# Moving the split of the streamed weights from ScalarE and VectorE to GpSimd, in a two-layer gated cross-attention kernel

## The chip, the cores and the metric

The kernel runs on one core of one Trainium2 chip. The time is that of the core's program, in microseconds (us) on the device. The kernel before takes 1228.4 us (median of 3 runs, 1228.24 to 1231.16).

The engines have these names in the profile: PE is TensorE (PEld its weight loads), DVE is VectorE, ACT is ScalarE, POOL is GpSimd, SP is SyncE, whose queue issues the transfers here.

## The reference

Two layers run over 1024 rows of 512 values (8 batches of 128). Each has a cross-attention and a feed-forward part, and each part is added to x through a tanh gate.

```python
x = x + tanh(g_xattn[0]) * L0_xattn(layernorm(x), ctx, Wq, Wk, Wv, Wo, q_norm_w, k_norm_w)  # 32 heads of 128, 8 kv heads, RMS norm of q and k
x = x + tanh(g_ffn[0])   * L0_ffn(layernorm(x), A, B, Wr, br)          # 8 experts of rank 16, softmax router
x = x + tanh(g_xattn[1]) * L1_xattn(layernorm(x), ctx, Wq, Wk, Wv, Wo) # 16 heads of 96, 4 kv heads
x = x + tanh(g_ffn[1])   * L1_ffn(layernorm(x), W_gate, W_up, W_down)  # silu(gate) * up, 1792 wide
# attention: keys and values from concat(context, latents), 256 rows per batch
# kv = concat([ctx, latents]); q = latents @ Wq; k = kv @ Wk; v = kv @ Wv
# out = softmax(q k^T * scale) v @ Wo
```

## The kernel before

Matrix products are done in float16 with a high and a low half of every operand: hi = f16(s * raw), lo = f16(s * raw - hi), where s is a scale that keeps the values in range. A product is three matmuls, hi*hi, hi*lo and lo*hi (`mm3`, lines 478 to 480). Both halves of each weight are made on the chip.

The attention is cut into 12 groups of 4 query heads with one kv head: groups 0 to 7 are the first layer (64 steps), 8 to 11 the second (32 steps). A group is run over the 8 batches, one batch in a step, so there are 96 steps. Step n, at place b = n mod 8 of its group g = n div 8, is a software pipeline. TensorE does the k and v projection of step T = n + 3 (`kv_proj`), the scores of step S = n + 1, the q projection of T, the output projection of step n - 1 (`project`) and the product of probabilities and values of step n (`values`), in this order. The order on each engine is the order of the code in its `step(n)`; waits are on counting semaphores.

What the other engines do in a step, in this order:

- ScalarE: high half of the attention output; squares of k for its norm (`k_squares`, tile junk); v; exponentials; q and its squares; high half of the probabilities (tile pieces); squares of raw weights, from which the scales come.
- VectorE: low half of the attention output (tile oT); row maxima; v; `k_rows_scaled` (tile kn, line 1107), which needs the factor kr from GpSimd; row sums; q; low half of the probabilities (pieces); the sum into x (`y_add`); the statistics of a layer norm (moments) in some steps.
- GpSimd: the layer norm's rstd where there is one; `k_norm` (tiles kvar, kr, lines 1417 and 1403), from the squares of k; in places 5, 0 and 3 the new scales of kv, q and o weights (`kv_scale`, `q_scale`, `o_scale`); `k_pieces` (tile k_rows, lines 1427 and 1429), which needs kn; `norm_rstd` of the next x tile in steps 0 to 2; `q_norm` (tiles qvar, rq), whose result is used two steps later.

Buffers around the change: the projections of k and v have one PSUM bank (7), so `kv_proj` of the next step waits until `k_rows_scaled` has written kn. Raw weights of the next group lie in one buffer each (raw_q, raw_kv, raw_o); the halves in two (wq, wkv, wo, by g mod 2).

Raw weights become halves in blocks of 128x512 (in the second layer 128x384 for q and kv). `weight_chunks(n)` lists the blocks of a step: the q blocks of group g + 1 at places 1 to 4, the o blocks of g + 1 at places 4 to 7 (three in the second layer), the k and the v block of g + 2 at places 6 and 7. So places 1, 2, 3 and 5 have one block, 4, 6 and 7 two, 0 none. In the first group step 0 has four o blocks, step 1 one, step 2 two, step 3 one and step 4 three. In all these are 110 blocks. In the kernel before, the last lines of ScalarE's step make the high half (`weight_hi`), and the last of VectorE's step the low half (`weight_low`).

GpSimd has a function `split` of three instructions a block (lines 1487, 1488 and 1490): hi = raw * s, raw = raw * s in place, lo = raw - hi. Before, it serves only the adapter's weights (tiles lw and lb) in steps 22 and 23.

Of the kernel before, what the change touches and what calls it, by code (L numbers as in the profile page):

```python
# [102 lines left out]
def build(nc, a):  # L103
    with ExitStack() as ctx:
# [658 lines left out]
        def _(act):  # L763
# [114 lines left out]
            def weight_hi(kind, g, j):  # L878
                if kind == "q":
                    act.wait_ge(scale_q, g + 1)  # L880
                    sl = q_cols(g, j)
                    copy(wq[g % 2][0][:, sl], raw_q[:, sl], group_pair(s_q, g)[:, 0:1]).then_inc(wq_hi, 1)
                elif kind == "kv":
                    act.wait_ge(scale_kv, 2 * g + 2)
                    copy(kv_part(wkv[g % 2][0], g, j), kv_part(raw_kv, g, j), group_pair((s_k, s_v)[j], g)[:, 0:1]
                         ).then_inc(wkv_hi, 1)
# [4 lines left out]

            def step(n):
# [42 lines left out]
                for chunk in weight_chunks(n):  # L935
                    weight_hi(*chunk)
# [7 lines left out]
            for k in range(KC):  # L944
                weight_hi("q", 0, k)
            for j in range(2):
                weight_hi("kv", 0, j)
# [68 lines left out]
        def _(dve):  # L1016
# [175 lines left out]
            def weight_low(kind, g, j):  # L1192
                if kind == "q":
                    dve.wait_ge(wq_hi, KC * g + j + 1)
                    sl = q_cols(g, j)
                    scaled_low(wq[g % 2][1][:, sl], raw_q[:, sl], group_pair(s_q, g)[:, 0:1], wq[g % 2][0][:, sl]
                               ).then_inc(wq_done, 1)
                elif kind == "kv":
                    dve.wait_ge(wkv_hi, 2 * g + j + 1)
                    scaled_low(kv_part(wkv[g % 2][1], g, j), kv_part(raw_kv, g, j), group_pair((s_k, s_v)[j], g)[:, 0:1],  # L1200
                               kv_part(wkv[g % 2][0], g, j)).then_inc(wkv_done, 1)
                else:
                    dve.wait_ge(wo_hi, o_blocks(g) + j + 1)
# [4 lines left out]
            def step(n):
# [53 lines left out]
                for chunk in weight_chunks(n):  # L1262
                    weight_low(*chunk)
# [383 lines left out]
```

## Time and profile before

| | |
|---|---|
| median of 3 runs | 1228.4 us |
| the profiled execution's own time | 1228.4 us |
| its span, first to last instruction | 1226.6 us |
| mean granted TensorE clock | 0.98 |
| PE busy | 1150.2 us, 94% |
| DVE busy | 857.8 us, 70% |
| ACT busy | 827.2 us, 67% |
| POOL busy | 342.7 us, 28% |

Step 1 of the main loop begins near 55 us, the steps of the first layer end near 700 us, those of the second near 1035 us; the feed-forward part of the second layer follows. In 40 slices of 30.7 us PE is at nine tenths or more from the fourth slice to the twenty-second, at seven or eight tenths in the three after that.

In the rows below, times of a timeline are the start in us from the first instruction and the length in us, then engine, line, operation, output<-inputs and shape; a bracket at the end is how long the engine had been idle and what ended it. A row with x4 is four instructions merged, from the first start to the last end.

### The profile page before, as it was taken

What the parts mean: (1) busy time and instruction counts of PE and PEld (TensorE: products, weight loads), DVE (VectorE), ACT (ScalarE), POOL (GpSimd) and SP (SyncE); (2) the same over time, 40 slices, a digit from 0 to 9 for tenths busy, and PEclk for the clock granted to TensorE, in tenths of its full rate; (3) what the DMA queues carried; (4) which work ended last, traced back from release to release, by engine and by line L of the source; (5) the groups of instructions that cost most, each with busy time, mean ns of one, the idle gap of its engine ahead of it and who ended that gap; (6) DMA issues with size and microseconds to landing.
All of it is one profiled execution on the core that took longest, in us unless ns stands there. A gap on an engine that the chain in (4) does not pass through costs nothing.

```text
span 1226.6 us, 22830 instructions
## 1 busy us (share of the span) xinstructions
PE 1150.2 (94%) x7263; PEld 725.8 (59%) x7263; DVE 857.8 (70%) x2083; ACT 827.2 (67%) x2709; POOL 342.7 (28%) x636
## 2 busy tenths in 40 slices
PE   7689999999999999999999877998999979799998
PEld 5455666665666666666666555565666746355554
DVE  5687777766777677677777877886888867743434
ACT  7778888887888788888887644566777755422221
POOL 4543333335543333333333322121111111000000
PEclk9899999999999999999999989999999989999999
DMA  7634556546645545555555422469756594200000
GB/s 240 143 95 107 126 120 140 120 105 113 125 108 125 126 114 118 126 141 120 103 107 118 86 74 52 93 110 275 155 132 144 120 163 104 57 2 1 35 1 35
DMA packets 391256, 134.32 MB, mean 110 GB/s; under 512 B 365408, under 2 KB 375904, under 8 KB 391136
## 3 DMA queue, kind: packets, MB, share of 16 engines
q1 hardware_dynamic: 389280, 129.19, 47.2%
q0 software_dynamic: 1856, 3.67, 1.4%
q8 instruction: 58, 0.95, 0.3%
q14 instruction: 62, 0.51, 0.2%
HBM read 39.21 MB, written 2.10 MB: 34 GB/s over the span
## 4 chain that ended last, share of the span: by engine, by line
PE 69%; DVE 9%; ACT 8%; DMA 4%; issue 4%; POOL 3%; SPq 2%; DVEq 0%; POOLq 0%; ACTq 0%
PE bank L478 19%; PE bank L479 19%; PE bank L480 19%; PE bank L686 8%; PE bank L705 4%; ACT probs L850 4%; DVE mx L1123 2%; DVE pieces L1021 1%; POOL rstd L1403 1%; DMA turned<-pieces 1%; SPq L393 1%; ACT pieces L765 1%; DMA raw_q<-in_wq_a 1%; DVE stats L1032 1%; DVE xT_lo L1018 1%
## 5 line engine op out<-in xcount | busy, mean ns | idle before, releaser
L765 ACT ACTIVATE pieces<-probs,rs 128x256 f16<-128x256 f32 x384 | 164.9, 520 | 11.6 <-DVE rs L1138 8.2
L1021 DVE SCALAR_TENSOR_TENSOR pieces<-probs,rs,pieces 128x256 f16<-128x256 f32 x384 | 162.1, 483 | 7.9 <-ACT pieces L765 7.7
L850 ACT ACTIVATE probs<-bank,nb,rq 128x256 f32<-128x256 f32 x256 | 140.9, 560 | 39.0 <-DVE nb L1128 39.0
L1123 DVE TENSOR_REDUCE mx<-bank 128x2 f32<-128x512 f32 x192 | 131.4, 684 | 49.6 <-PE bank L480 49.0
L768 ACT ACTIVATE junk<-bank 128x128 bf16<-128x128 f32 x384 | 101.4, 283 | 69.3 <-PE bank L480 69.3
L478 PE MATMUL bank<-wo_hi,oT 128*128 128x512 f16 x352 | 137.5, 391 | 3.0 <-issue 2.5
L478 PE MATMUL bank<-wq,xT_hi 128*128 128x512 f16 (+1 forms) x384 | 139.8, 364 | 0.0
L479 PE MATMUL bank<-wq,xT_hi 128*128 128x512 f16 (+1 forms) x384 | 139.4, 363 | 0.0
L480 PE MATMUL bank<-wq,xT_lo 128*128 128x512 f16 (+1 forms) x384 | 139.2, 363 | 0.0
L479 PE MATMUL bank<-wo_lo,oT 128*128 128x512 f16 x352 | 137.1, 389 | 0.0
L480 PE MATMUL bank<-wo_hi,oT 128*128 128x512 f16 x352 | 136.4, 388 | 0.0
L1021 DVE SCALAR_TENSOR_TENSOR q_rows<-bank,q_rows 128x512 f16<-128x512 f32 (+1 forms) x96 | 61.2, 638 | 92.9 <-ACT junk L768 84.3
L478 PE MATMUL bank<-wkv,cT_hi 128*128 128x256 f16 (+1 forms) x384 | 102.3, 266 | 10.1 <-DVE cT_lo L1021 9.3
L1427 POOL CAST k_rows<-kn 128x256 f16<-128x256 f32 (+1 forms) x96 | 36.5, 380 | 260.1 <-DVE kn L1110 170.3
L478 PE MATMUL bank<-k_half,q_half 128*128 128x256 f16 (+1 forms) x384 | 104.6, 272 | 1.2 <-DMA k_half<-k_rows 1.2
L480 PE MATMUL bank<-k_half,q_half 128*128 128x256 f16 (+1 forms) x384 | 104.6, 272 | 0.0
L479 PE MATMUL bank<-k_half,q_half 128*128 128x256 f16 (+1 forms) x384 | 104.5, 272 | 0.0
L478 PE MATMUL bank<-wkv,xT_hi 128*128 128x256 f16 (+1 forms) x384 | 102.5, 267 | 0.0
L479 PE MATMUL bank<-wkv,xT_hi 128*128 128x256 f16 (+1 forms) x384 | 102.4, 267 | 0.0
L480 PE MATMUL bank<-wkv,xT_lo 128*128 128x256 f16 (+1 forms) x384 | 102.4, 267 | 0.0
L480 PE MATMUL bank<-wkv,cT_lo 128*128 128x256 f16 (+1 forms) x384 | 102.2, 266 | 0.0
L479 PE MATMUL bank<-wkv,cT_hi 128*128 128x256 f16 (+1 forms) x384 | 102.2, 266 | 0.0
(189 smaller groups left out, 2784.4 us busy)
## 6 DMA issues: line engine op xcount, KB each, us to landing
raw_o<-in_wo_a SPq DMA_DIRECT2D x8, 1024.0 KB, 6.5
raw_q<-in_wq_a SPq DMA_DIRECT2D x7, 1024.0 KB, 6.1
raw_kv<-in_wkv_a SPq DMA_DIRECT2D x8, 512.0 KB, 3.8
turned<-pieces SPq DMA_TRANSPOSE x192, 2.8
raw_q<-in_wq_c SPq DMA_DIRECT2D x4, 768.0 KB, 5.3
raw_o<-in_wo_c SPq DMA_DIRECT2D x4, 768.0 KB, 5.3
down_rest<-in_down_t POOLq DMA_DIRECT2D x2, 1024.0 KB, 10.0
ff_in<-in_gate_t SPq DMA_DIRECT2D x1, 1792.0 KB, 7.5
```

The costliest lines, as they stand in the source:

```text
L393: sp.dma_start_transpose(turned_in[:, n % 2, i], halves[:, i, :]).then_inc(pturned[i], 16)
L478: pe.matmul(out, w[0], m[0], start=start, stop=False)
L479: pe.matmul(out, w[0], m[1], start=False, stop=False)
L480: return pe.matmul(out, w[1], m[0], start=False, stop=stop)
L686: last = pe.matmul(out[:, :], w[:, k, m * P:(m + 1) * P], xT[i][:, k, toks], start=k == 0 and i == 0, stop=k == KC - 1 and i == 1)
L705: last = pe.matmul(bank[t][:, :], hT[n % 2][i][:, t * P:(t + 1) * P], down_w(m), start=m == 0 and i == 0, stop=m == MT - 1 and i == 1)
L765: return act.activation(out, in_, ACT.Copy, scale=scale)
L768: return act.activation(out, in_, ACT.Square, scale=scale, accum_out=total)
L850: act.activation(probs[:, h, :], bank[h // 2][:, (h % 2) * KV:(h % 2 + 1) * KV], ACT.Exp, bias=nb[:, h:h + 1], scale=scale, accum_out=sums ...
L1021: return dve.scalar_tensor_tensor(out, in_, scale, hi, ALU.mult, ALU.subtract)
L1123: dve.tensor_reduce(mx[:, pr], chunks(bank[i][:, :], 2), AX.X, ALU.max, negate=True).then_inc(mx_done, 1)
L1427: pool.tensor_copy(k_piece[:, 0, :, 0:L.hd], rows).then_inc(khi_done, 1)
```

## The change

The blocks of all 110 entries of `weight_chunks` are made by GpSimd: `weight_chunk` calls `split`, right behind `k_pieces` in GpSimd's step and ahead of `norm_rstd` of the next x tile and of `q_norm`. `weight_hi` and `weight_low` are gone from ScalarE's and VectorE's step. The six blocks of group 0 that are made before the loop (q and kv) stay on ScalarE and VectorE. The waits are of the same kind: TensorE and the queue wait for the same counts of wq_done, wkv_done and wo_done.

```diff
-            def weight_hi(kind, g, j):                         # ScalarE
-                if kind == "q":
-                    act.wait_ge(scale_q, g + 1)
-                    sl = q_cols(g, j)
-                    copy(wq[g % 2][0][:, sl], raw_q[:, sl], group_pair(s_q, g)[:, 0:1]).then_inc(wq_hi, 1)
...
             def step(n):                                       # ScalarE
...
-                for chunk in weight_chunks(n):
-                    weight_hi(*chunk)
...
-            def weight_low(kind, g, j):                        # VectorE
-                if kind == "q":
-                    dve.wait_ge(wq_hi, KC * g + j + 1)
-                    sl = q_cols(g, j)
-                    scaled_low(wq[g % 2][1][:, sl], raw_q[:, sl], group_pair(s_q, g)[:, 0:1], wq[g % 2][0][:, sl]
-                               ).then_inc(wq_done, 1)
...
-                for chunk in weight_chunks(n):
-                    weight_low(*chunk)
...
             def split(raw, out, s, scaled, count, done):       # GpSimd, as before
                 hi, lo = out
                 pool.tensor_scalar(hi, raw, s, None, ALU.mult)
                 pool.tensor_scalar(raw, raw, s, None, ALU.mult).then_inc(scaled, 1)
                 pool.wait_ge(scaled, count)
                 pool.tensor_tensor(lo, raw, hi, ALU.subtract).then_inc(done, 1)
+
+            def weight_chunk(kind, g, j):
+                if kind == "q":
+                    if g >= 2:
+                        pool.wait_ge(q_done, NT * (g - 1))
+                    sl = q_cols(g, j)
+                    split(raw_q[:, sl], [w[:, sl] for w in wq[g % 2]], group_pair(s_q, g)[:, 0:1],
+                          wq_scaled, KC * (g - 1) + j + 1, wq_done)
...
                 if T < N:
                     k_pieces(T)
+                for chunk in weight_chunks(n):
+                    weight_chunk(*chunk)
                 if n == 22:
                     for j, s in enumerate((s_l, s_r)):
                         split(lora_part(raw_lw, j), [lora_part(w, j) for w in lw], s[:, 0:1], lw_scaled, j + 1, lw_done)
```

GpSimd's order in an ordinary step of the first layer, before: `k_norm`, `k_pieces`, `q_norm`, and the next step's `k_norm`.

```order
L1417 TENSOR_TENSOR kvar<-ksum,ek 128x2
L1403 TENSOR_TENSOR kr<-kvar,half_neg 128x2
L1427 CAST k_rows<-kn 128x256
L1429 TENSOR_TENSOR k_rows<-kn,k_rows 128x256
L1438 TENSOR_SCALAR qvar<-qsum,eq,rqc 128x4
L1403 TENSOR_TENSOR rq<-qvar,half_neg 128x4
```

The same place in step 6 (place 6: the k block of group 2 and an o block of group 1), now; the lines have moved by 16 to 20.

```order
L1397 TENSOR_TENSOR kvar<-ksum,ek 128x2
L1383 TENSOR_TENSOR kr<-kvar,half_neg 128x2
L1407 CAST k_rows<-kn 128x256
L1409 TENSOR_TENSOR k_rows<-kn,k_rows 128x256
L1471 TENSOR_SCALAR wkv<-raw_kv,s_k 128x4x128
L1472 TENSOR_SCALAR raw_kv<-raw_kv,s_k 128x4x128
L1474 TENSOR_TENSOR wkv<-raw_kv,wkv 128x4x128
L1471 TENSOR_SCALAR wo_hi<-raw_o,s_o 128x512
L1472 TENSOR_SCALAR raw_o<-raw_o,s_o 128x512
L1474 TENSOR_TENSOR wo_lo<-raw_o,wo_hi 128x512
L1418 TENSOR_SCALAR qvar<-qsum,eq,rqc 128x4
L1383 TENSOR_TENSOR rq<-qvar,half_neg 128x4
```

Six instructions now stand between `k_pieces` and `q_norm`, and so ahead of the next step's `k_norm`.

VectorE's order at the end of step 2 and the start of step 3, before.

```order
L1021 SCALAR_TENSOR_TENSOR pieces<-probs,rs,pieces 128x2x128 x4
L1158 SCALAR_TENSOR_TENSOR x<-bank,ty,x 128x512
L1032 BN_STATS stats<-x 128x6
L1034 BN_AGGR moments<-stats 128x2
L1042 TENSOR_SCALAR xn<-x,moments,rstd 128x512
L1021 SCALAR_TENSOR_TENSOR wkv<-raw_kv,s_v,wkv 128x4x128
L1021 SCALAR_TENSOR_TENSOR wq<-raw_q,s_q,wq 128x512
L1021 SCALAR_TENSOR_TENSOR oT<-bank,oT 128x512
```

And now.

```order
L1009 SCALAR_TENSOR_TENSOR pieces<-probs,rs,pieces 128x2x128 x4
L1146 SCALAR_TENSOR_TENSOR x<-bank,ty,x 128x512
L1020 BN_STATS stats<-x 128x6
L1022 BN_AGGR moments<-stats 128x2
L1030 TENSOR_SCALAR xn<-x,moments,rstd 128x512
L1009 SCALAR_TENSOR_TENSOR oT<-bank,oT 128x512
```

The two low halves that stood between xn and oT are gone; xn still needs rstd, which GpSimd now makes behind its blocks.

## Rows read from the trace of the kernel before

**Rows 1.** Windows: from:to, length, then busy time of PE, PEld, DVE, ACT, POOL; clock; DMA.

```profile
107.00:280.00 173.00, 173.00 (x1116) 108.18 (x1115) 124.00 (x308) 144.02 (x514) 61.73 (x113) 1.00 0.52 121
280.00:320.00 40.00, 37.85 (x234) 22.25 (x232) 28.64 (x71) 31.08 (x114) 29.37 (x43) 1.00 0.59 100
320.00:660.00 340.00, 340.00 (x2179) 211.52 (x2177) 243.15 (x612) 279.47 (x1003) 123.09 (x224) 1.00 0.54 122
```

**Rows 2.** Timeline of POOL, one step of the first layer and the next `k_norm`.

```profile
153.29 0.20 POOL L1417 TENSOR_TENSOR kvar<-ksum,ek 128x2 f32<-128x2 f32 x1 [4.04 <-ACT junk L768]
153.56 0.70 POOL L1403 TENSOR_TENSOR kr<-kvar,half_neg 128x2 f32<-128x2 f32 x1
156.03 0.40 POOL L1427 CAST k_rows<-kn 128x256 f16<-128x256 f32 x1 [1.77 <-DVE kn L1107]
156.50 0.69 POOL L1429 TENSOR_TENSOR k_rows<-kn,k_rows 128x256 f16<-128x256 f32 x1
158.22 0.34 POOL L1438 TENSOR_SCALAR qvar<-qsum,eq,rqc 128x4 f32<-128x4 f32 x1 [1.03 <-ACT junk L768]
158.65 1.01 POOL L1403 TENSOR_TENSOR rq<-qvar,half_neg 128x4 f32<-128x4 f32 x1
163.69 0.20 POOL L1417 TENSOR_TENSOR kvar<-ksum,ek 128x2 f32<-128x2 f32 x1 [4.04 <-ACT junk L768]
```

**Rows 3.** Timeline of DVE and PE in the same step: kn, and the next `kv_proj`.

```profile
155.36 0.60 DVE L1107 SCALAR_TENSOR_TENSOR kn<-bank,kr,k_weight 128x128 f32<-128x128 f32 x2
...
160.17 0.27 PE L478 MATMUL bank<-wkv,cT_hi 128*128 128x256 f16 x1
```

**Rows 4.** Timeline of POOL in steps 22 and 23: the two whole blocks that it splits.

```profile
292.98 1.58 POOL L1487 TENSOR_SCALAR lw_hi<-stage,s_l 128x512 f16<-128x512 f32 x1
...
296.22 1.43 POOL L1490 TENSOR_TENSOR lw_lo<-stage,lw_hi 128x512 f16<-128x512 f32 x1
...
298.91 0.34 POOL L1438 TENSOR_SCALAR qvar<-qsum,eq,rqc 128x4 f32<-128x4 f32 x1
...
307.86 1.57 POOL L1487 TENSOR_SCALAR lb_hi<-stage,s_b 128x512 f16<-128x512 f32 x1
309.41 1.80 POOL L1488 TENSOR_SCALAR stage<-stage,s_b 128x512 f32<-128x512 f32 x1
311.29 1.16 POOL L1490 TENSOR_TENSOR lb_lo<-stage,lb_hi 128x512 f16<-128x512 f32 x1
```

**Rows 5.** Timeline of DVE: low halves of the probabilities, beside and without those splits.

```profile
158.83 1.66 DVE L1021 SCALAR_TENSOR_TENSOR pieces<-probs,rs,pieces 128x256 f16<-128x256 f32 x4
...
296.17 2.63 DVE L1021 SCALAR_TENSOR_TENSOR pieces<-probs,rs,pieces 128x256 f16<-128x256 f32 x4
```

**Rows 6.** Timeline of POOL: `kv_scale` of place 5, and the adapter's scales in step 21.

```profile
113.07 0.70 POOL L1403 TENSOR_TENSOR s_k<-nrm,both_half 128x2 f32<-128x2 f32 x1 [0.38 <-DVE nrm L1056]
...
114.89 0.40 POOL L1427 CAST k_rows<-kn 128x256 f16<-128x256 f32 x1
...
282.37 0.70 POOL L1403 TENSOR_TENSOR s_l<-nrm,both_half 128x2 f32<-128x2 f32 x1
...
285.57 0.56 POOL L1427 CAST k_rows<-kn 128x256 f16<-128x256 f32 x1
```

**Rows 7.** Timeline of POOL, DVE and PE around steps 0 and 1.

```profile
58.65 0.19 POOL L1407 TENSOR_SCALAR var_e<-moments 128x1 f32<-128x1 f32 x1 [5.34 <-DVE moments L1034]
...
60.02 2.72 DVE L1021 SCALAR_TENSOR_TENSOR wo_lo<-raw_o,s_o,wo_hi 128x512 f16<-128x512 f32 x4
...
63.40 0.39 PE L478 MATMUL bank<-wo_hi,oT 128*128 128x512 f16 x1
```

**Rows 8.** Timeline of PE at the start of `kv_proj` in step 4, after a wait.

```profile
95.95 0.27 PE L478 MATMUL bank<-wkv,cT_hi 128*128 128x256 f16 x1 [2.21 <-DVE cT_lo L1021]
...
96.81 0.42 PE L479 MATMUL bank<-wkv,cT_hi 128*128 128x256 f16 x1
...
99.80 0.38 PE L478 MATMUL bank<-wkv,xT_hi 128*128 128x256 f16 x1
```

More of the change, by code:

```diff
@@ L934, in step, with q_block_hi, kv_block_hi @@
                     square_lora()
-                for chunk in weight_chunks(n):
-                    weight_hi(*chunk)
+            def q_block_hi(k):
+                act.wait_ge(scale_q, 1)
+                copy(wq[0][0][:, q_cols(0, k)], raw_q[:, q_cols(0, k)], s_q[:, 0:1]).then_inc(wq_hi, 1)
+            def kv_block_hi(j):
+                act.wait_ge(scale_kv, 2)
+                copy(kv_part(wkv[0][0], 0, j), kv_part(raw_kv, 0, j), (s_k, s_v)[j][:, 0:1]).then_inc(wkv_hi, 1)
             square_q(0, 0)
@@ L944, in _ @@
             for k in range(KC):
[L945 removed]
+                q_block_hi(k)
             for j in range(2):
[L947 removed]
+                kv_block_hi(j)
             context_hi(0)
@@ L1261, in step, with q_block_low, kv_block_low @@
                     norm_stats(2, lora)
-                for chunk in weight_chunks(n):
-                    weight_low(*chunk)
+            def q_block_low(k):
+                dve.wait_ge(wq_hi, k + 1)
+                scaled_low(wq[0][1][:, q_cols(0, k)], raw_q[:, q_cols(0, k)], s_q[:, 0:1], wq[0][0][:, q_cols(0, k)]
+                           ).then_inc(wq_done, 1)
+            def kv_block_low(j):
+                dve.wait_ge(wkv_hi, j + 1)
+                scaled_low(kv_part(wkv[0][1], 0, j), kv_part(raw_kv, 0, j), (s_k, s_v)[j][:, 0:1],
+                           kv_part(wkv[0][0], 0, j)).then_inc(wkv_done, 1)
             norm_stats(0, 0)
@@ L1445, in scale_pair, with group_pair @@
                 return power(out, mean.to_broadcast([P, 2]), both_half[:, :])
+            def group_pair(s, g):
+                c = 2 * (g % 2)
+                return s[:, c:c + 2]
             def k_eps(g, tiles):
@@ L1490, in split @@
                 pool.tensor_tensor(lo, raw, hi, ALU.subtract).then_inc(done, 1)
+            def weight_chunk(kind, g, j):
[5 more added lines that the diff above has]
+                          wq_scaled, KC * (g - 1) + j + 1, wq_done)
+                elif kind == "kv":
+                    if g >= 2:
+                        pool.wait_ge(kv_done, NT * (g - 1))
+                    split(kv_part(raw_kv, g, j), [kv_part(w, g, j) for w in wkv[g % 2]],
+                          group_pair((s_k, s_v)[j], g)[:, 0:1],
+                          wkv_scaled, 2 * (g - 1) + j + 1, wkv_done)
+                else:
+                    if g >= 2:
+                        pool.wait_ge(y_done, NT * (g - 1))
+                    sl = slice(j * D, (j + 1) * D)
+                    split(raw_o[:, sl], [w[:, sl] for w in wo[g % 2]], group_pair(s_o, g)[:, 0:1],
+                          wo_scaled, o_blocks(g) + j + 1, wo_done)
             def context_scales(i, tiles):
```

29 lines of the change are left out of this document (5 added, 24 removed).

## The prediction

> **What bounds the kernel now.** I read the page's busy shares and slices first, then windows over the first layer, then the timeline of one step on GpSimd, VectorE and TensorE, and last the places where GpSimd already splits a block.
>
> From 107 to 280 us and from 320 to 660 us TensorE is busy for the whole window, 173.00 of 173.00 and 340.00 of 340.00 us [rows 1]. In these 513 us nothing that ScalarE or VectorE is spared can shorten the run. They are 143 and 279 us busy there of 173 and 340, VectorE 124 and 243, so both have room. Time can be won only outside: in the start, in the 40 us from 280 us on (TensorE idle 2.15 us), and after 660 us.
>
> Time can be lost wherever GpSimd makes TensorE wait. A step of the first layer lasts 10.40 us (`k_norm` starts at 153.29 and 163.69 [rows 2]). GpSimd's step: `k_norm` 153.29 to 154.26, idle until kn comes, `k_pieces` 156.03 to 157.19, `q_norm` 158.22 to 159.66, then idle for 4.04 us. It looks free, but the order is fixed, and its next `k_norm` stands behind whatever is put after `k_pieces`. The chain from there is short: kr, then kn on VectorE (0.60 us), then TensorE's next `kv_proj`, which started at 160.17 [rows 3], 6.88 us after this `k_norm`. A late `k_norm` needs 0.97 for itself, 0.60 for kn and about 0.1 for two hand-overs, 1.67 us. So `k_norm` may be 6.88 - 1.67 = 5.2 us late for nothing; each us beyond is a us of TensorE.
>
> **What one block costs on GpSimd.** The trace has two whole blocks of 128x512 made by the same three instructions [rows 4]: 292.98 to 297.65, 4.67 us, and 307.86 to 312.45, 4.59 us. Both lay beside VectorE's pieces. The shortest forms are 1.57, about 1.6 and 1.16, with gaps 4.4 us. I take 4.6 for the first block of a step, which meets the pieces, and 4.4 for each further one: 4.6, 9.0, 13.4 and 17.8 us for one to four. Blocks 384 wide I scale to 3.3. The operation is shown, so the bounds are near: 4.3 and 5.15 (below).
>
> **An ordinary group of the first layer (1, 3, 4, 5).** GpSimd's work in a step, from `k_norm` to the end of `q_norm`, is 3.90 + 1.44 = 5.34 us plus the blocks if it is on time. If it is late, kn is waited for only 1.74 us from the start of `k_norm`: 1.74 + 1.16 + 1.44 = 4.34 plus blocks. At place 5 `kv_scale` (1.82 us, from 113.07 to 114.89 [rows 6]) fills that wait: 0.97 + 1.82 + 1.16 + 1.44 = 5.4 plus blocks. Against 10.40:
> - places 1 to 3, one block: 5.34 + 4.6 = 9.94. It fits, by 0.46.
> - place 4, two blocks: 14.34, so 3.94 late.
> - place 5, one: 10.0, 3.54 late.
> - place 6, two: 13.34, 6.48 late, 1.28 beyond 5.2. TensorE waits 1.28.
> - place 7, two: 2.94 more. TensorE waits 2.94.
> - place 0, none: at most 5.4, and GpSimd has caught up.
>
> That is 4.2 us a group, 16.8 for four. In a late step VectorE stands before kn, and ScalarE behind it before its pieces, but the pieces they owe take 1.66 us [rows 5] and the row sums and q little more, and the product that reads the turned probabilities is the last of TensorE's step, so no second wait comes of it.
>
> **The other groups.** Group 0 has three blocks at place 4: 5.34 + 13.4 - 10.4 = 8.34 late (3.14 beyond), then 4.8, 7.74 (2.54 beyond), and 2.94: 8.6 us. Group 2 has the adapter's work as well: scales from 282.37 to 285.57 in step 21, 3.2 us [rows 6], and splits from 292.98 to 298.91, 5.9 us, in step 22 and 4.4 in step 23 [rows 4]. In the kernel before GpSimd had room for them. Now: place 5, 3.94 - 0.4 + 3.2 = 6.74, 1.54 beyond; place 6, 2.94 + 5.9 = 8.84; place 7, 2.94 + 4.4 = 7.34: 17.7, less the 2.15 us that TensorE idles there already [rows 1], 15.6. Group 6 prepares narrow k and v blocks, 7.9 us at places 6 and 7: 0.2 and 1.84, 2.0 us. Group 7's late steps have no `k_norm` behind them: 0. Sum of the groups: 8.6 + 16.8 + 15.6 + 2.0 = 43.
>
> **The start.** In step 0 four o blocks stand ahead of `norm_rstd`, which waited 5.34 us behind `k_pieces` for the moments and began at 58.65 [rows 7]. 17.8 us of blocks make it 12.5 late. VectorE waits for it with xn, in order, and everything behind. It gets back the four low halves, 60.02 to 62.67, so 9.8 us stay. TensorE's first `project`, at 63.40, needs both the fourth block and that chain, and comes near 73. Step 2 has two blocks in about the same window of 5.3 to 5.9 us: 3.2 late, less two low halves of 0.7: 1.8. In steps 1 and 3 one block fits, but VectorE's pieces, on its chain here, go from 1.66 to 2.63 us beside a split [rows 5], against one low half saved: +0.3 each. Sum 12, bounds 8 (the pieces don't grow and the relief counts twice) and 15.
>
> **The clock.** After a wait of TensorE in step 4 its matmuls of 256 columns go from 0.27 to 0.42 us each until 99.80, about 3.2 us at the lower of the two clocks, 1.2 instead of 2.4 GHz [rows 8]; that loses 1.6 us. Other waits of the kind were not followed by it. Behind place 7's wait TensorE is the bound again, so the loss would count there, once a group in seven groups: 0 to 11 us. I take 6.
>
> **The second layer.** GpSimd has no `k_norm` or `q_norm`, and steps average over 10 us (32 in the 335 us from 700 to 1035). At most 3.3 + 4.6 us of blocks stand there beside `k_pieces`, whose result is used two steps later. In steps 60 to 63 the rstd of two norms stands behind the blocks, about where its moments come. I take 0, between -2 (ScalarE and VectorE shorter in their chains) and +4.
>
> The wait for weights themselves I cost at nothing: the q block of place 4 comes first in its step and is read last by the next step's `q_proj`, all others have a step or more; loads into the raw buffers are issued behind the turns of a later step than the one that ends the block. Without this cover a step would lose up to one block, 4.6 us a group.
>
> **Sum.** 43 + 12 + 6 + 0 = 61. The profiled span 1226.6 becomes 1287.6; with the 1.8 us around it, 1289. The profiled execution took 1228.4, which is the median of the three runs.
>
> **Where a rule speaks for more.** The pieces, which read two tiles of SBUF, take 2.63 us for four beside the splits and 1.66 without; beside the second split it is one GpSimd instruction that grew, 1.80 us [rows 4, 5]. The Trainium skill, SBUF — State Buffer, section Who interferes with whom, has VectorE instructions with two SBUF inputs and GpSimd instructions that read SBUF exclude each other by a lock held for the whole instruction. By that rule each of the four pieces could wait for a whole GpSimd instruction; the trace agrees only in part: 2.63 is 0.97 more than 1.66, not four times 1.6.
>
> **Rivals.**
> - *Mutual exclusion costs GpSimd too.* Every instruction of a block grows by about 0.25, as the two that met the pieces did (1.80 for 1.6, 1.43 for 1.16 [rows 4]): 5.15 us a block. An ordinary group then loses 4.5 + 4.2 = 8.7 (4 groups 35), group 0 14, group 2 20, group 6 6, the start 14, the clock 6: 95, so 1324 us. Or each of the four pieces waits a whole instruction of 1.6: VectorE's step, 7.5 us (124.00 / 173.00 x 10.40 [rows 1]), grows by 6.4 to 13.9 and becomes the bound, 3.5 us over in some 50 steps with blocks: near 1400. I give that 2% and the milder form 13%. For: one of the pieces' groups grew by 1.0. Against: after the change only the pieces read two SBUF tiles in most steps, for 1.7 of 10.4 us, so most instructions of a block meet nothing. 15% together.
> - *GpSimd keeps up in the ordinary groups.* With blocks of c us the lateness is 2c - 5.06, 3c - 10.06, 5c - 16.1 and 7c - 22.2 at places 5, 6, 7 and 0; the last stays under 5.2 for c below 3.9. Then only the start and group 2 lose, 1240 to 1255. Against: no block in the trace is under 4.4. 6%.
> - *Faster.* If GpSimd's blocks fitted everywhere, steps 1 to 4, where ScalarE and VectorE chains bound TensorE, would win up to one or two low halves and high halves a step, some 6 us in all: 1222. It decides for this only if a block takes under about 2.5 us, so that two fit the 5.06 us between `k_pieces` and the latest start of `q_norm`. 3%; and no change by two such effects in balance 3%.
>
> **How the numbers follow.** The forecast has 73%, with a range of its own from 1262 (blocks of 4.4, no clock loss, start 8) to 1310 (full clock loss, start 15, second layer +4). 1289 is its middle. To hold the time 8 times in 10 the range is 1258 to 1318. A measurement tells no change within about 0.3%, 3.7 us. Faster 3%, same 3%, slower 94%.
>
> **What would show it.** Right: in the first layer's chain, waits of TensorE's `kv_proj` for kn, at places 6 and 7 of each group and none at 1 to 5; POOL busy about 460 us more (86 wide blocks of 4.4 and 24 narrow ones of 3.3); `project` of step 0 near 73 us; steps 22 and 23 near 19 and 18 us long. Wrong: no idle of TensorE between 120 and 280 us (GpSimd keeps up); blocks of over 5 us, or pieces of over 4 us for four (exclusion); waits of TensorE for wq, wo or turned instead of kn (another chain is the late one).

## The result and the profile after

| | before | after |
|---|---|---|
| median of 3 runs | 1228.4 us | 1288.46 us (1287.38 to 1291.2) |
| ratio | | 1.0487, 95% interval 1.0452 to 1.0521 |
| the profiled execution's own time | 1228.4 us | 1286.45 us |
| its span | 1226.6 us | 1284.3 us |
| mean granted TensorE clock | 0.98 | 0.965 |

The kernel is 60 us slower; 1289 had been forecast. The page first: busy time of each engine with its share of the span and its instructions, GpSimd's busy tenths, the clock's tenths, and a group of instructions (busy, mean ns | idle time before them and what ended it).

```profile
PE 1167.1 (91%) x7263; PEld 728.5 (57%) x7263; DVE 856.5 (67%) x1973; ACT 764.3 (60%) x2599; POOL 804.0 (63%) x966
...
POOL 4788979978978978889889765247376640100000
PEclk8889999999889999999999998999999998899999
...
L1009 DVE SCALAR_TENSOR_TENSOR pieces<-probs,rs,pieces 128x256 f16<-128x256 f32 x384 | 219.6, 630 | 7.3 <-ACT pieces L761 5.4
```

GpSimd does 461.3 us more (804.0 against 342.7), and its slices repeat a pattern of nines and an eight or seven, a group of eight steps each. ScalarE lost 62.9 us, VectorE only 1.3: its low halves of the probabilities grew by 57.5 us (219.6 against 162.1) and took the room of the low halves of the weights.

The waits view of TensorE (us in total, times, the longest) has two rows that grew.

```profile
PE bank L474 <- DVE kn L1095: 27.5, 15, 4.6
...
PE bank L503 <- DVE xn L1030: 19.2, 9, 8.0
```

Fifteen `kv_proj` wait for kn, one of them (0.15 us) ahead of the main loop; before, one did, there too, for 0.8 us. For xn the kernel before waited 10.0 us in 6 waits. A third row, whose releaser the view calls "issue", grew from 12.2 us in 4 waits to 17.2 in 7; one of these is read below. No row names the halves of the weights (the 3.1 us of line 589 for wq are the small product for the scales, which waits for ScalarE's squares). GpSimd's timeline in group 3, from the last step that is on time (answers [rows 2]):

```profile
397.09 0.20 POOL L1397 TENSOR_TENSOR kvar<-ksum,ek 128x2 f32<-128x2 f32 x1 [0.50 <-ACT junk L764]
...
411.23 0.20 POOL L1397 TENSOR_TENSOR kvar<-ksum,ek 128x2 f32<-128x2 f32 x1
...
421.24 0.20 POOL L1397 TENSOR_TENSOR kvar<-ksum,ek 128x2 f32<-128x2 f32 x1
...
424.05 1.74 POOL L1471 TENSOR_SCALAR wkv<-raw_kv,s_k 128x512 f16<-128x512 f32 x1
...
428.62 1.56 POOL L1471 TENSOR_SCALAR wo_hi<-raw_o,s_o 128x512 f16<-128x512 f32 x1
...
432.95 0.34 POOL L1418 TENSOR_SCALAR qvar<-qsum,eq,rqc 128x4 f32<-128x4 f32 x1
...
434.38 0.20 POOL L1397 TENSOR_TENSOR kvar<-ksum,ek 128x2 f32<-128x2 f32 x1
...
447.52 0.19 POOL L1397 TENSOR_TENSOR kvar<-ksum,ek 128x2 f32<-128x2 f32 x1
...
454.06 0.19 POOL L1397 TENSOR_TENSOR kvar<-ksum,ek 128x2 f32<-128x2 f32 x1 [1.36 <-ACT junk L764]
```

With one block a step `k_norm` still waits half a us for its squares (0.50): the step fits. Behind place 4 it comes 14.14 us after the last instead of 10.40, 3.74 late; then 10.01, so 3.35 late; then 13.14, 6.09 late; then 13.14 again. At 454.06 it waits for ScalarE again: GpSimd has caught up. A whole block takes 4.57 us beside the pieces (424.05 to 428.62) and 4.33 after them (to 432.95). TensorE in the same steps:

```profile
436.04 0.28 PE L474 MATMUL bank<-wkv,cT_hi 128*128 128x256 f16 x1 [0.67 <-DVE kn L1095]
...
439.11 0.20 PE L589 MATMUL bank<-ssq,ones 128*128 128x1 bf16 x2 [0.28 <-ACT wq L764]
...
449.19 0.28 PE L474 MATMUL bank<-wkv,cT_hi 128*128 128x256 f16 x1 [2.03 <-DVE kn L1095]
```

Each `kv_proj` starts 1.66 us after its `k_norm` (434.38 to 436.04, 447.52 to 449.19). Measured between the starts of matmuls these three waits are 0.83, 0.44 and 2.20 us; the bracket is about 0.16 less, as it counts from the modelled end of the matmul before.

One larger wait is not for kn. In its step 21 GpSimd makes the adapter's scales between `k_norm` and `k_pieces`, and is late already. Its timeline, then the queue's, then TensorE's `values` of step 22:

```profile
309.16 0.20 POOL L1397 TENSOR_TENSOR kvar<-ksum,ek 128x2 f32<-128x2 f32 x1
...
315.10 0.40 POOL L1407 CAST k_rows<-kn 128x256 f16<-128x256 f32 x1
...
316.28 2.08 SPq L401 DMA_TRANSPOSE k_half<-k_rows  x1
318.46 1.25 SPq L395 DMA_TRANSPOSE q_half<-q_rows  x1
319.81 2.60 SPq L389 DMA_TRANSPOSE turned<-pieces  x2
...
324.01 0.46 PE L474 MATMUL bank<-turned,v_hi 128*128 128x512 f16 x1 [2.38 <-issue]
```

The turn of k is issued at 316.28, when k_rows is there, and those of q and of the probabilities stand behind it in the queue. The second of the two at 319.81 is issued 1.3 us later and lands 2.8 us after that, at 323.9; TensorE starts at 324.01. The bracket says "issue", and only the queue's rows tell what it waited for. In steps 6 and 9 `values` waits 0.5 us. The kernel before has a wait at the same `values` of step 22 too, with a bracket of 1.10 at 295.62.

Where the time went, by stage, is read from TensorE's timeline: the stretches between the first matmuls of `values` of two steps, this kernel less the one before. Group g runs here from `values` of step 8g + 2 to that of 8g + 10, since its late steps are those in which TensorE runs 8g + 8 and 8g + 9; group 0 starts at step 4. The four columns on the right are experiments below.

| stage | forecast | after | start_back | kv_spread | adapter_back | combined |
|---|---|---|---|---|---|---|
| start, to step 4 | 12 | 12.5 | 0.2 | 12.5 | 10.6 | -1.0 |
| group 0 | 8.6 | 8.4 | 1.3 | 4.9 | 9.6 | 0.0 |
| group 1 | 4.2 | 5.2 | 3.7 | 0.3 | 5.2 | 0.0 |
| group 2 | 15.6 | 16.0 | 15.9 | 11.3 | -1.3 | -2.3 |
| group 3 | 4.2 | 5.2 | 5.2 | 0.0 | 5.3 | 0.0 |
| group 4 | 4.2 | 3.6 | 5.2 | 0.0 | 5.2 | 0.0 |
| group 5 | 4.2 | 4.0 | 3.6 | 0.0 | 5.2 | 0.0 |
| group 6 | 2.0 | 1.8 | 1.9 | 0.0 | 1.8 | 0.0 |
| steps 59 to 66 | 0 | -0.2 | 0.1 | -0.3 | -0.5 | -1.0 |
| steps 67 to 95 | 0 | 0.4 | 1.7 | 5.4 | 0.8 | 3.8 |

The forecast had 6 us for the clock beside these, 61 in all; the column of after holds its clock losses and adds up to 56.8 before rounding; with 0.9 ahead of the start it gives the 57.7 by which the span grew. Each column is one execution. How much of a row can be chance is shown by dummy6 and dummy7 below, which add nothing to a step ahead of step 10: their step 1 is 2.4 and 2.2 us longer than that of the kernel before, step 2 1.5 shorter and step 4 1.7 shorter. In the first layer behind step 4 the steps that no edit touches repeat to 0.01 us, but for the adapter's (21 to 24).

### The profile page after: what moved, and what is told of

Read it like the earlier page. It is cut to its first block and busy times, and to the rows that moved or that the text cites. A ratio compares the mean times of both kernels' runs of the same rounds, so it can differ in the third digit from the quotient of the medians.

```text
span 1284.3 us, 22940 instructions
## 1 busy us (share of the span) xinstructions
PE 1167.1 (91%) x7263; PEld 728.5 (57%) x7263; DVE 856.5 (67%) x1973; ACT 764.3 (60%) x2599; POOL 804.0 (63%) x966
## 5 line engine op out<-in xcount | busy, mean ns | idle before, releaser
L1009 DVE SCALAR_TENSOR_TENSOR pieces<-probs,rs,pieces 128x256 f16<-128x256 f32 x384 | 219.6, 630 | 7.3 <-ACT pieces L761 5.4
L474 PE MATMUL bank<-wkv,cT_hi 128*128 128x256 f16 (+1 forms) x384 | 104.2, 271 | 36.8 <-DVE kn L1095 27.5
L1095 DVE SCALAR_TENSOR_TENSOR kn<-bank,kr,k_weight 128x128 f32<-128x128 f32 x128 | 38.7, 344 | 105.4 <-POOL kr L1383 105.4
L474 PE MATMUL bank<-wkv,xT_hi 128*128 128x256 f16 (+1 forms) x384 | 104.6, 272 | 0.0
L475 PE MATMUL bank<-wkv,xT_hi 128*128 128x256 f16 (+1 forms) x384 | 104.6, 272 | 0.0
L475 PE MATMUL bank<-wkv,cT_hi 128*128 128x256 f16 (+1 forms) x384 | 104.4, 272 | 0.0
```

Of the source, the lines that this page charges most:

```text
L474: pe.matmul(out, w[0], m[0], start=start, stop=False)
L475: pe.matmul(out, w[0], m[1], start=False, stop=False)
L1009: return dve.scalar_tensor_tensor(out, in_, scale, hi, ALU.mult, ALU.subtract)
L1095: dve.scalar_tensor_tensor(out, rows, kr[:, c:c + 1], k_weight, ALU.mult, ALU.mult).then_inc(kn_done, 1)
```

## The experiments

Two theories stood against each other. A, that of the forecast: GpSimd's order is fixed, and blocks make `k_norm` (or the norm's rstd) late beyond what TensorE allows. B: the blocks cost by their being there, through the SBUF that GpSimd and VectorE share or simply by the amount moved.

**start_back: the blocks of the start back on ScalarE and VectorE.** They are four o blocks of group 0 and the q, k and v blocks of group 1.

```diff
+def on_pool(kind, g):
+    return (kind, g) not in (("o", 0), ("kv", 1), ("q", 1)) and (kind == "o" or g >= 1)
...
                 for chunk in weight_chunks(n):                 # ScalarE; VectorE alike
+                    if not on_pool(*chunk[:2]):
                         weight_hi(*chunk)
...
                 for chunk in weight_chunks(n):                 # GpSimd
+                    if on_pool(*chunk[:2]):
                         weight_chunk(*chunk)
```

> The o blocks of group 0 and the q, k and v blocks of group 1 go back to ScalarE and VectorE; all others stay on GpSimd. Theory A (GpSimd's fixed order, late k_norm and rstd): the 13.3 us that the changed kernel lost by step 4 go, and of the 8.5 us of steps 4 to 9 about 1.7 stay, since step 4 now has one block on GpSimd instead of three: 1288.5 - 13.3 - 6.8 = 1268, plus or minus 3. Theory B (the loss comes from GpSimd and VectorE shutting each other out of SBUF, so it is spread over all block steps): 10 of 110 blocks less, 5 us less, 1283.

Measured 1268.43 us (1267.38 to 1269.82), ratio to the kernel before 1.0336 (1.0317 to 1.0355). The start and group 0 lose 1.5 us instead of 21.0, the rest is as it was (table). That is A's number; B's 1283 is out. In GpSimd's timeline rstd is made at 59 us again, where [rows 7] has 58.65, after the same wait of 5.34:

```profile
59.01 0.19 POOL L1420 TENSOR_SCALAR var_e<-moments 128x1 f32<-128x1 f32 x1 [5.34 <-DVE moments L1046]
```

**kv_spread: the two k and v blocks at places 7 and 0 instead of 6 and 7.** All blocks are on GpSimd; only their place changes.

```diff
-            if b in (6, 7) and 2 <= g + 2 < GROUPS:
-                found.append(("kv", g + 2, b - 6))
+            if b == 7 and 2 <= g + 2 < GROUPS:
+                found.append(("kv", g + 2, 0))
+            if b == 0 and 2 <= g + 1 < GROUPS:
+                found.append(("kv", g + 1, 1))
```

> All 110 blocks on GpSimd, but the k and the v block of group g+2 stand at places 7 and 0 instead of 6 and 7, so an ordinary group has two blocks in a step only at places 4 and 7. Theory A: lateness of k_norm 3.9, 3.5, 2.1, 5.0, under the 5.2 us that cost nothing, so groups 1, 3, 4, 5 and 6 lose nothing (with the blocks at 6 and 7 they lost 3.5 to 5.2 each), group 0 about 4, group 2 about 11, the start 13: 1228.4 + 29 = 1257 to 1262. Theory B (mutual exclusion of GpSimd and VectorE): as many blocks beside as many pieces, so 1288 as in the changed kernel.

Measured 1259.97 us (1259.1 to 1263.1), ratio 1.0264 (1.0245 to 1.0284). Groups 3 to 6 lose nothing at all. Its `k_norm` in group 3:

```profile
383.33 0.20 POOL L1432 TENSOR_TENSOR kvar<-ksum,ek 128x2 f32<-128x2 f32 x1 [0.49 <-ACT junk L781]
...
397.49 0.20 POOL L1432 TENSOR_TENSOR kvar<-ksum,ek 128x2 f32<-128x2 f32 x1
...
416.36 0.20 POOL L1432 TENSOR_TENSOR kvar<-ksum,ek 128x2 f32<-128x2 f32 x1
...
429.52 0.20 POOL L1432 TENSOR_TENSOR kvar<-ksum,ek 128x2 f32<-128x2 f32 x1
```

Against 383.33 plus 10.40 a step the three others, one, three and four steps on, are 3.76, 1.83 and 4.59 us late. GpSimd has the same work and is late through most of the group, and TensorE does not notice: what counts is only what lies beyond the allowed lateness. B would have kept the loss. In the second layer, steps 67 to 95, this kernel is 5.4 us longer than the kernel before, and combined, with the same places, 3.8; start_back has 1.7 there and the changed kernel 0.4. How much of that comes of the new places is not shown.

**dummy6, dummy7, dummy9: the lateness alone.** The kernel before, with six, seven or nine scalings of an unused tile behind `k_pieces` at place 2 of groups 1 to 6. They are extra work whose result nobody reads.

```diff
                 if T < N:
                     k_pieces(T)
+                if n % NT == 2 and 8 <= n < 56:
+                    for i in range(6):                         # 7, 9
+                        if n > 10 or i:
+                            pool.wait_ge(idle_done, 6 * (n // NT - 1) + i)
+                        pool.tensor_scalar(idle_w, idle_r, 1.0, None, ALU.mult).then_inc(idle_done, 1)
```

> The kernel before, blocks on ScalarE and VectorE, with extra work on GpSimd alone: six times a 128x512 scaling of an unused tile behind k_pieces at place 2 of groups 1 to 6, about 9.9 us each time. Theory A: k_norm of place 3 is 5.34 + 9.9 - 10.4 = 4.8 us late, less than 5.2, so nothing is lost: 1228 to 1230. Theory B (every microsecond of long GpSimd work beside VectorE costs VectorE, and that the run): 59 us of GpSimd work is 13% of the 460 us that the change added, so about 8 us of its 60: 1236.

> The kernel before, with seven instead of six or nine idle scalings of 128x512 on GpSimd at place 2 of groups 1 to 6 (they compute nothing that is used). Seven take 7 x 1.57 = 11.0 us, so the next k_norm is 5.34 + 11.0 - 10.4 = 5.9 us late. Theory A with an allowed lateness of 5.2: six waits of kv_proj for kn of 0.7 to 1.1 us, 4 to 7 us, and if the clock falls behind each as after the waits of 4.2 us (1.6 us each), 10 more: 1232.5 to 1235 us without, up to 1245 with it. Rival: the allowed lateness is that between six (none lost) and nine (4.2 a wait), a straight line from nine says 4.2 - 2 x 1.57 = 1.06 a wait; if instead the loss begins in some other way (with the number of instructions beside VectorE's), 2/3 or 1/3 of the 38.8 us of nine over six show here, 13 or more: 1241 and above with waits above 2 us.

> As the run with six, with nine scalings at each of the six places, about 14.9 us. Theory A: k_norm of place 3 is 9.8 us late, 4.6 beyond 5.2; six places give 28 us, and up to 1.6 us each for the lower clock behind the wait: 1256 to 1266. Theory B: 89 us of GpSimd work, 12 us: 1240.

Measured: six 1229.66 us, ratio 1.0017 (1.0003 to 1.0031); seven 1239.12 us, 1.0084 (1.0069 to 1.0100); nine 1266.97 us, 1.0321 (1.0297 to 1.0345). GpSimd's timeline of the three: the `k_norm` before the scalings and the one after them. Six:

```profile
162.12 0.20 POOL L1419 TENSOR_TENSOR kvar<-ksum,ek 128x2 f32<-128x2 f32 x1 [4.03 <-ACT junk L770]
...
177.21 0.20 POOL L1419 TENSOR_TENSOR kvar<-ksum,ek 128x2 f32<-128x2 f32 x1
```

Seven, here with the scalings, and TensorE's `kv_proj` in a second fence:

```profile
335.65 0.20 POOL L1419 TENSOR_TENSOR kvar<-ksum,ek 128x2 f32<-128x2 f32 x1 [4.04 <-ACT junk L770]
...
339.53 11.44 POOL L1557 TENSOR_SCALAR hidden<-hidden 128x512 f32<-128x512 f32 x7
...
352.40 0.20 POOL L1419 TENSOR_TENSOR kvar<-ksum,ek 128x2 f32<-128x2 f32 x1
```

```profile
354.07 0.28 PE L480 MATMUL bank<-wkv,cT_hi 128*128 128x256 f16 x1 [0.92 <-DVE kn L1109]
```

Nine, and its TensorE:

```profile
163.56 0.20 POOL L1419 TENSOR_TENSOR kvar<-ksum,ek 128x2 f32<-128x2 f32 x1 [4.03 <-ACT junk L770]
...
183.38 0.20 POOL L1419 TENSOR_TENSOR kvar<-ksum,ek 128x2 f32<-128x2 f32 x1
```

```profile
185.06 0.34 PE L480 MATMUL bank<-wkv,cT_hi 128*128 128x256 f16 x1 [3.99 <-DVE kn L1109]
185.18 0.42 PE L481 MATMUL bank<-wkv,cT_hi 128*128 128x256 f16 x1
```

The next `k_norm` is 15.09, 16.75 and 19.82 us after the last instead of 10.40: 4.7, 6.35 and 9.4 late. TensorE's step shows no wait for six, one of 1.08 for seven and 4.16 for nine, between starts. Lateness less wait is 6.35 - 1.08 = 5.27 and 9.4 - 4.16 = 5.26: the allowed lateness, read as 5.2 before, is 5.26, and below it no `kv_proj` waits.

What six lost is in steps 21 to 23, 0.9 us together, and in step 45, another 0.9, each time with a wait at the small product for the scales. Seven came out above the 1232.5 to 1235 expected: a scaling took 1.63 us in a row (11.44 for seven), not 1.57, and besides the six waits (6.4 us) its profiled execution lost 1.75 us in step 21 and 0.6 in step 45, at the small product for the scales; none of the six waits was followed by a lower clock.

All six waits of nine were: the row at 0.42 is a matmul at 1.2 GHz, one of 13 to 16 in five of the cases and of 28 in the sixth. Each step is 16.0 to 17.6 us instead of 10.4, which is 1.4 to 1.7 more than its wait, in the sixth 2.9. That put nine a us above its range.

**adapter_back: the k and v blocks of group 4 and the o blocks of group 3 back.** These are the ones in the adapter's steps. The diff is that of start_back, with `(kind, g) not in (("kv", 4), ("o", 3))`.

> All blocks on GpSimd as in the changed kernel, but the k and v blocks of group 4 and the o blocks of group 3, which are made in steps 20 to 23, are back on ScalarE and VectorE. Theory A (fixed order of GpSimd, k_norm late): group 2 then has only single q blocks and, in steps 21 to 23, the adapter's scales and splits, as in the kernel before, so its 16.0 us of loss go and nothing else changes: 1288.5 - 16 = 1272.5 us, 1269 to 1276. Rival B (the loss goes with the amount of work moved, some 60 us over 110 blocks, 0.55 us a block): 6 blocks back give 3.3 us, 1285 us.

Measured 1271.73 us (1270.59 to 1273.22), ratio 1.0355 (1.0335 to 1.0374): 16.7 us for 6 of 110 blocks. Group 2 is 1.3 us shorter than in the kernel before, the others keep their loss. The loss goes with the place, not with the amount.

**before_pieces: the blocks ahead of `k_pieces`.** GpSimd waits there for kn, so it would be less late.

```diff
+                for chunk in weight_chunks(n):
+                    weight_chunk(*chunk)
                 if T < N:
                     k_pieces(T)
-                for chunk in weight_chunks(n):
-                    weight_chunk(*chunk)
```

> The blocks stand between k_norm and k_pieces instead of behind k_pieces, so they use the 1.7 to 1.8 us in which GpSimd waits for kn. By the path from k_norm to kn alone an ordinary group then has 3.57 us plus blocks a step, is 2.2, 1.8, 3.9 and 6.1 us late at places 4 to 7, only 0.9 beyond the 5.2 allowed: 4 groups lose 4 instead of 17 us, group 2 about 8, group 0 about 5, the start 12, in all near 1258. Theory A says more: k_pieces itself comes 7.2 us later plus the lateness, the transfer that turns k stands ahead of the one that turns the probabilities on the same queue, and that one has some 10 us before TensorE wants it; at places 6 and 7 it is 1 and 3 us beyond, 4 to 5 us a group, so the wait moves from kn to turned and little is won: 1275 to 1292. Rival B (place does not matter, the loss is one of shared memory ports): 1286 to 1290, with the waits still for kn.

Measured 1309.68 us (1308.19 to 1311.66), ratio 1.0664 (1.0644 to 1.0684), above every number expected. The mechanism is the one that A named, and that of step 22 above; its size was missed. The queue's timeline and TensorE's `values`:

```profile
409.02 1.20 SPq L416 DMA_TRANSPOSE k_half<-k_rows  x1
410.31 1.25 SPq L410 DMA_TRANSPOSE q_half<-q_rows  x1
411.66 2.61 SPq L404 DMA_TRANSPOSE turned<-pieces  x2
```

```profile
415.91 0.38 PE L489 MATMUL bank<-turned,v_hi 128*128 128x512 f16 x1 [1.86 <-issue]
```

The queue waits for k_rows until 409.02, with the turn of q and the two of the probabilities behind it, 1.3 us each to issue; the last, issued at 413.0, lands 2.8 us later, at 415.8, and TensorE starts at 415.91. Nor is it two waits of 1 and 3 us a group but three, in group 3 of 2.06, 2.06 and 1.95, behind places 4, 6 and 7. The start lost 10.1 us, group 0 14.1, of which 8.19 one wait of this kind behind its three blocks, and the second layer 10 us, for which nothing had been expected. No `kv_proj` of groups 1 to 6 waits for kn.

**at_end: the blocks behind `q_norm`.** The same two lines, moved to the end of GpSimd's step.

> All 110 blocks on GpSimd, but behind q_norm, at the end of its step, instead of behind k_pieces. In the start norm_rstd of step 0 no longer stands behind four blocks, but these begin only near 61 us and end near 79, and project of step 0 needs them: the start loses 5 or 6 us more, 18. In an ordinary group an on-time step takes 6.37 plus the blocks, a late one 4.34 plus the blocks: 5.0 late behind place 4, 4.6 behind 5, 7.5 behind 6 (2.3 beyond 5.2), 2.9 more behind 7: 5.2 us where the changed kernel lost 4.2 by the same reckoning. Sum 1288.5 + 6 + 5 = 1299 us, 1292 to 1306, waits still for kn. Rival (q_norm's lateness was what cost): then the loss goes, under 1250.

Measured 1306.21 us (1305.6 to 1308.5), ratio 1.0632 (1.0615 to 1.0649): 0.2 us above the upper end of the range. The start lost 18.4 as expected; TensorE's `project` of step 0 waits block by block (two of its four waits):

```profile
69.99 0.59 PE L489 MATMUL bank<-wo_hi,oT 128*128 128x512 f16 x1 [3.42 <-POOL wo_lo L1503]
...
78.63 0.61 PE L489 MATMUL bank<-wo_hi,oT 128*128 128x512 f16 x1 [2.86 <-POOL wo_lo L1503]
```

The ordinary groups lost 5.5 to 6.8 (expected 5.2), and step 5 another 4.4: there `q_proj` waits 2.96 us for the last q block of group 1. That is the cover for weights of the forecast, gone.

**q_and_l2 and layer2_only: fewer blocks moved.** The diff is that of start_back with another predicate, `g >= 9 if kind != "q" else g >= 1` and `g >= 8 and (kind, g) != ("kv", 8)`.

> On GpSimd are the q blocks of all groups (one a step at places 1 to 4, 44 blocks), and the kv and o blocks of groups 9 to 11 only; the rest is on ScalarE and VectorE as in the kernel before. Theory A: one block a step fits (9.94 of 10.40 us), step 0 has none on GpSimd, so the first layer loses nothing and no kv_proj waits; 1227 to 1231 us. Rival B (loss goes with the amount moved, 0.55 us a block): 61 blocks, 1262 us.

> On GpSimd are only the blocks of the second layer's groups: q and o of groups 8 to 11, k and v of groups 9 to 11; they are made from step 57 on. Theory A: 1227 to 1230 us: no k_norm of the first layer stands behind them except in steps 57 to 60, and the steps of the second layer have spare time; up to 2 us may be won at steps 61 to 63, where VectorE and ScalarE stand in TensorE's way (step 63 was 2.4 us shorter in the changed kernel). Rival B (amount moved): 0.55 us for each of 39 blocks, near 1249.

Measured 1228.9 us, ratio 1.0004 (0.9992 to 1.0016), with 59 blocks on GpSimd, and 1227.34 us, ratio 0.9997 (0.9986 to 1.0008), with 34 (the counts of 61 and 39 in the expectations were too high). Groups 3 to 6 have all steps at 10.40 to 10.46 us in both, but for the one of 10.84 that the kernel before has as well: one block a step at places 1 to 4 is free. The gain hoped for is below what 12 runs of each can tell. Their profiled executions were 1224.6 and 1224.3 us, 4 us under that of the kernel before, and would have passed for a gain; among its own runs the kernel before has 1224.98 too. Steps 59 to 66 were 1.2 and 1.9 us shorter in them, and may be really so.

**combined: kv_spread, start_back and adapter_back together.** 94 blocks on GpSimd.

> The three earlier edits together: the k and v blocks of a group at places 7 and 0, and the blocks of the start (o of group 0, q, k and v of group 1) and of the adapter's steps (k and v of group 4, o of group 3) back on ScalarE and VectorE. 94 of the 110 blocks stay on GpSimd. Theory A: no k_norm is over 5.2 us late, so nothing is left of the 60 us: 1226 to 1232 us, no wait of kv_proj for kn. Rival B (each block moved costs something by itself, from what the single edits left): the single edits gave 20.0, 28.5 and 16.8 us, 65 in all; if they were independent the kernel would be faster than before, 1223; if the loss goes with the amount, 94 x 0.55 = 52, 1280.

Measured 1228.75 us (1224.52 to 1233.08), ratio 1.0000 (0.9986 to 1.0014). Groups 0, 1 and 3 to 6 are, to 0.01 us, as long as before. With 94 of 110 blocks moved nothing of the 60 us is left; the three edits gave 20.0, 28.5 and 16.7 us by themselves, 65 in all, 5 more than there was, since group 0 and group 2 each lost by two of the causes. Nothing is won either: in the one profiled execution the start is 1.0, group 2 2.3 and steps 59 to 66 1.0 us shorter than before, steps 67 to 95 3.8 longer, and the medians agree.

## Why the prediction was right, and where not

**What bounds it.** TensorE had no idle time in 513 us of the first layer [rows 1], so the change could only lose there. combined bears this out: GpSimd's 94 blocks instead of the others' buy nothing.

**A block.** Forecast 4.6 and 4.4, 17.8 for four; measured 4.57 and 4.33, and four in step 0 from 54.79 to 72.57, 17.78. The narrow blocks of the second layer, scaled to 3.3, took 3.5 to 4.1 us, 3.7 in the mean, so a block shrinks by less than its width; the second layer lost 0.1 us all the same. GpSimd's total came to 461 against about 460.

**Allowed lateness.** Forecast 5.2, measured 5.26 twice, and 1.66 from `k_norm` to `kv_proj` against 1.67.

**An ordinary group.** Forecast 4.2: 1.28 and 2.94. Measured 3.5 without the clock: 0.83, 0.44 and 2.20. The lateness was over-read by 0.2 (3.94 for 3.74) and a late step's length by 0.2 (13.34 for 13.14). The 0.44 the forecast did not name: ScalarE's pieces come late behind the row sums, so its squares of raw weights do, and the small product for the scales waits in TensorE's queue. It costs nothing of its own, because the wait for kn behind it is shorter by as much.

**Group 0.** Forecast 8.6, all of it waits for kn: 3.14, 2.54 and 2.94. Measured 8.4: 2.80, 1.84 and 2.20 for kn, 6.8 in all, and about 1.5 in two waits of `values` (0.5 each) and one at the small product (0.4), which the forecast did not have. That the number fits so well is luck.

**Group 2.** Forecast 15.6, measured 16.0, and its undoing gave 16.7. But the forecast has 17.7 us of waits for kn, 1.54, 8.84 and 7.34. The first is not there: in its place `values` waits 2.55 for the turned probabilities, which the forecast had excluded ("no second wait comes of it"), since it followed the late step on VectorE and ScalarE and not on the queue. That step of the reasoning failed: it left out that the turn of the probabilities stands behind the turn of the late k in one queue; before_pieces, which makes the same thing happen in every group, shows how dear it can be. A sign of it was in the trace of before: 1.10 of the 2.15 us of idle time that the forecast deducted there is the wait of this very `values`. The other two waits are 4.77 and 4.15; TensorE itself ran at a mean clock of 0.87 and 0.78 in the two stretches ahead of and between them (324.0 to 337.4 and 342.1 to 355.7), so what takes it 10.4 us took 13.3 and 13.1, and that filled the waits. With the waits the two steps came to 18.1 and 17.2 us, where near 19 and 18 had been forecast. A slow TensorE ahead of a wait for somebody else costs nothing.

**The start.** Forecast 12, measured 12.5; but the parts were not as forecast. Timeline of GpSimd, VectorE and TensorE:

```profile
72.66 0.19 POOL L1387 TENSOR_SCALAR var_e<-moments 128x1 f32<-128x1 f32 x1
...
73.54 0.58 DVE L1030 TENSOR_SCALAR xn<-x,moments,rstd 128x512 f32<-128x512 f32 x1 [12.16 <-POOL rstd L1383]
...
74.18 1.11 PE L503 MATMUL bank<-ident,xn 128*128 128x128 f32 x4 [8.02 <-DVE xn L1030]
75.09 0.63 PE L474 MATMUL bank<-wo_hi,oT 128*128 128x512 f16 x1
```

rstd stands right behind the blocks, as forecast, and `project` starts at 75.1, not near 73: the whole execution was 1.5 us later here (the blocks begin at 54.79, where `k_pieces` of before ends at 53.31; `kv_proj` at 57.8, 56.30 before), and TensorE, back from 8 us of waiting, runs at 1.2 GHz (0.63 for 0.38) until 78.5. Step 1 gives 12.4 us where 9.8 were forecast. Step 2, forecast 1.8 longer, was 1.8 shorter, and step 3, forecast 0.3 longer, 1.7. The sum held because these misses offset each other, which is luck; and as steps 1, 2 and 4 differ by 1.5 to 2.4 us between executions with the same work, as said below the table, none of the single misses is sure.

**The clock.** Forecast 6 (0 to 11) in seven groups, the term with the widest bounds. Of the ordinary groups it is 3.4 in the changed kernel: groups 1 and 3 lost 1.7 each, groups 4 and 5 none. Waits of the same length, in the same place of the same program, are followed by the lower clock or not:

```profile
258.56 0.28 PE L474 MATMUL bank<-wkv,cT_hi 128*128 128x256 f16 x1 [2.02 <-DVE kn L1095]
...
259.33 0.42 PE L475 MATMUL bank<-wkv,cT_hi 128*128 128x256 f16 x1
...
537.78 0.28 PE L474 MATMUL bank<-wkv,cT_hi 128*128 128x256 f16 x1 [2.02 <-DVE kn L1095]
537.90 0.27 PE L475 MATMUL bank<-wkv,cT_hi 128*128 128x256 f16 x1
```

Over the changed kernel, start_back and adapter_back there are twelve ordinary groups with this wait: eight lost 5.2 to 5.3 us and four 3.6 to 4.0, nothing between (table). The longer wait of 2.80 us in group 0 was not followed by it in the changed kernel, nor in adapter_back. What decides it no run here shows.

**The second layer.** Forecast 0 (-2 to +4), measured +0.1 (-0.2 and 0.4 in the table): step 60 became 1.6 us longer, step 63 2.4 shorter.

**The rival of mutual exclusion** had 15%. Its mild form wanted 5.15 us a block; the wide ones took 4.3 to 4.8, 4.5 in the mean. What happened instead is in the tile view of pieces (durations in ns, least, median, most), after and before:

```profile
L1009 DVE SCALAR_TENSOR_TENSOR pieces<-probs,rs,pieces x384: 471/479/1410, 40.7 to 1121.9; 128x256 f16<-128x256 f32 x192
```

```profile
L1021 DVE SCALAR_TENSOR_TENSOR pieces<-probs,rs,pieces x384: 473/479/1378, 39.7 to 1064.2; 128x256 f16<-128x256 f32 x192
```

The median did not move; of 384, 68 took over 0.9 us against 1 before, up to 0.93 more than the median. The Trainium skill, SBUF — State Buffer, section Who interferes with whom, has such a pair exclude each other for a whole instruction. That the two get in each other's way the trace shows; that they do so for the whole instruction it does not. Of the pieces that lie wholly inside one scaling of 128x512 on GpSimd, 49 of the 51 that start in its first 0.5 us grew, to at most 0.91 us; none of the 43 that start 0.7 us into it or later did (0.47 to 0.48). Timeline of GpSimd, then of VectorE, one of the 43:

```profile
424.05 1.74 POOL L1471 TENSOR_SCALAR wkv<-raw_kv,s_k 128x512 f16<-128x512 f32 x1
...
425.10 0.47 DVE L1009 SCALAR_TENSOR_TENSOR pieces<-probs,rs,pieces 128x256 f16<-128x256 f32 x1
```

So four in a row take 2.3 us in the mean, against 1.7 before, and not 1.7 plus four GpSimd instructions. VectorE had the room: in combined the pieces are as slow (62 of 384 over 0.9 us), and groups 0, 1 and 3 to 6 are as long as before. The 57.5 us cost no step of the first layer.

**The sum.** Forecast 61, measured 60 between the medians and 57.7 between the two profiled executions, from which the parts are read. What is missing is in the ordinary groups, 2.7 us of waits and 2.6 of the clock, and the median lies 2 us above the profiled execution. The mechanism is right, with the one step that failed under group 2 and again in group 0; that 1289 lies within 0.6 us of the median is luck.

## What to carry to other kernels

An engine that is 28% busy can still have no room: write down how late each of its short, waited-for instructions may be, and follow what is put ahead of them step by step, and through the queues that wait for their results as well. The same 110 blocks, with two in each group moved by one step, cost 28 us less here. And where one engine already has no idle time, taking work off its helpers can at best be neutral, so the move needs another reason.

## What the runs showed of the hardware that was not expected

- The allowed lateness is sharp: `k_norm` 4.7 us late makes no `kv_proj` wait in six groups, 6.35 makes each wait 1.08, 9.4 makes it 4.16.
- Behind waits of 1.08 us the clock never fell (6 of 6), behind 4.16 to 4.23 always (6 of 6, 1.4 to 1.7 us each and once 2.9), behind 2.2 us in 8 of 12 cases, behind 2.8 us in neither of 2.
- In the changed kernel VectorE's low half of the probabilities, which reads two tiles of SBUF, grows when it starts in the first 0.5 us of a GpSimd scaling of 1.6 to 1.8 us (49 of 51), and not from 0.7 us on (none of 43).
- GpSimd's scalings, with one input tile, are slower than its difference of two. For the o blocks (128x512), mean ns of one:

```profile
L1471 POOL TENSOR_SCALAR wo_hi<-raw_o,s_o 128x512 f16<-128x512 f32 x44 | 71.6, 1628 | 0.0
L1472 POOL TENSOR_SCALAR raw_o<-raw_o,s_o 128x512 f32<-128x512 f32 x44 | 69.3, 1575 | 0.0
...
L1474 POOL TENSOR_TENSOR wo_lo<-raw_o,wo_hi 128x512 f16<-128x512 f32 x44 | 51.4, 1167 | 3.7
```

The Trainium skill, GPSIMD Engine Reference, section Engine selection, has two-input operations at about half of VectorE's speed and one-input ones roughly at line rate. For two inputs the trace is near it: the difference takes 1.17 us, and VectorE made a whole low half of 128x512, with two inputs and a scale, in 0.68 us [rows 7]. For one input it is not: the scalings take 1.58 and 1.63 us, where VectorE's one-input instruction on 128x512 (xn, the row at 73.54) takes 0.58. The measurement decides, and two of a block's three instructions are the dear ones.
